# Dense experts of a two-layer transformer: weight loads, semaphores and loops of one stage rewritten

## The chip, the cores and the metric

The kernel runs on one core of a Trainium2 chip. The metric is device time in microseconds (us), median of several runs. Engines: PE (TensorE, matmuls), ACT (ScalarE), DVE (VectorE), POOL (GpSimd), SP (SyncE, which here only issues transfers).

## What is computed

Two layers of cross attention, each followed by an expert layer, over x of 2048 x 256 in float32. The stage in question is the first expert layer, with eight experts of 256 x 256 and 256 slots each:

```
probs = softmax(x @ Wr + br); gate = max(probs); idx = argmax(probs)
pos   = place of the row among those of its expert; kept if pos < C (= 256)
expert_in[e, c] = gate * x            # for the row with place c in expert e
h   = relu(expert_in @ W1[e] + b1[e])
eo  = h @ W2[e] + b2[e]
out = gate * eo[idx, pos]
```

## The kernel before

The program is a row of stages, each in a block of its own that ends with a barrier of all engines: prepare, attention of layer 0, router, experts, gather, attention of layer 1, head experts (`program`, L2325). The router writes the gated rows into `slots_in` in HBM with indirect transfers of POOL (L727) and waits for them; `experts` reads `slots_in`, 256 rows per expert, and writes `slots_out`; gather reads that back with indirect transfers (L1098).

`experts` (L921) goes over eight experts with every buffer twice (`b` is 0 or 1), in a hardware loop of three turns with two experts each and then two experts written out (`both`, L955). The engines meet through semaphores:

- SP (L963) first issues b2 of all experts, broadcast over 128 partitions (L978, 1 MB). Then per expert: a wait for `hidden`, which frees rows and W1 of two experts before; the rows (L970) and W1 (L972), both counted on `first_in[b]`; a wait for `made`; W2 (L974) and b1 as a column (L976, 256 elements of 4 B), both on `second_in[b]`.
- PE (L1020): `turn` waits for `first_in` and transposes the rows (L1026, f_pT). Per expert: wait for `xsT_ready`; W1 matmuls (L1034, f_ph); `turn` of the next expert; wait for `hT_ready` and `second_in`; W2 matmuls (L1044, f_pe).
- DVE (L1003): wait for b2; copy of f_pT to f_xsT (L1007), one expert ahead; addition of b2 to f_pe into f_eo (L1014).
- ACT (L992): ReLU with b1 from f_ph to f_hT (L998).
- POOL (L982): store of f_eo (L986), then a wait until it has landed, which frees f_eo for DVE.

`hold` (L58) is a wait with an increment of a semaphore behind it. `m.work` are four buffers of 128 x 2 x 512, which the router uses for its division (L646) and the second layer later on. A load with columns out of order also stands elsewhere: L2106 loads 16 x 128 biases as columns, 2048 elements of 4 B, in one transfer. After gather, POOL clears all semaphores that were taken since the last clearing, with one range operation (L100).

## Time and profile before

| | |
|---|---|
| median of 3 runs | 1421.56 us (1419.52 to 1421.77) |
| profiled execution, its own time | 1418.21 us |
| its span in the trace | 1416.6 us |
| PE busy | 1125.1 us (79%) |
| DVE, ACT, POOL busy | 838.4, 802.4, 287.2 us |
| mean granted clock of PE | 0.893 of full speed |
| 438 to 446 us: PE busy, clock, DMA share | 1.11 us, 0.50, 0.86 |
| 446 to 487 us: PE busy, clock, DMA share | 36.22 us, 0.93, 0.56 |

The stage of the dense experts lies between 437.4 and 490.9 us of the span. Times in the trace are counted from the span's start. Busy times of PE are modelled from pipelined matmuls. A float32 matmul of the source shows as two in the trace (64 for 32 at L1034). "idle before <- X" in the timeline is the time for which the engine had nothing to do and what ended it. The granted clock is 0.50 at 1.2 GHz and 1.00 at 2.4 GHz.

### The profile page before, as it was taken

Reading aid. Unit: us, or ns where it says so; the run is one execution under the profiler, and the core shown is the slowest. Engines: PE = TensorE matmul, PEld = TensorE weight load, DVE = VectorE, ACT = ScalarE, POOL = GpSimd, SP = SyncE. Lnnn points to the kernel's source line nnn. Section 1 sums busy time; section 2 is a strip of 40 time slices with the busy share of each in tenths; the row PEclk is TensorE's granted clock in tenths of the full one; section 3 lists DMA queues with packets and bytes.
Section 4 is the critical chain, followed back from the end, with each engine's and each line's share of the span. In section 5 each row is a group of like instructions: output and inputs, shape, how many; then the busy total and the mean of one; then the engine's idle time right before and its main releaser. Section 6 shows DMA issues by size and latency. Waiting matters only on the chain. (4 is left out here: it accounts for less than half of the span.)

```text
span 1416.6 us, 19028 instructions
## 1 busy us (share of the span) xinstructions
PE 1125.1 (79%) x6706; PEld 383.0 (27%) x6708; DVE 838.4 (59%) x1251; ACT 802.4 (57%) x1299; POOL 287.2 (20%) x360
## 2 busy tenths in 40 slices
PE   6675888888354633688898999999988899988887
PEld 4452121211333511222332223323221122222212
DVE  3545776763460335567778887697414566666654
ACT  3541576767010111154575675676777888887685
POOL 3100001100332140122233241253250101105100
PEclk9887899989686966587999999999998999999998
DMA  7864234421504514242432233222009909060550
GB/s 218 245 204 100 63 95 104 107 75 43 179 32 128 159 27 152 80 117 52 113 87 63 56 82 71 58 58 47 16 19 208 189 13 220 21 134 1 134 127 16
DMA packets 109271, 138.63 MB, mean 98 GB/s; under 512 B 27765, under 2 KB 91294, under 8 KB 104950
## 3 DMA queue, kind: packets, MB, share of 16 engines
q1 hardware_dynamic: 102070, 122.87, 34.4%
q0 software_dynamic: 7104, 14.53, 4.1%
q8 instruction: 54, 0.88, 0.3%
q14 instruction: 43, 0.35, 0.1%
HBM read 99.24 MB, written 40.51 MB: 99 GB/s over the span
## 5 line engine op out<-in xcount | busy, mean ns | idle before, releaser
L1864 ACT ACTIVATE t_prob<-t_s 128x512 f32<-128x512 f32 (+4 forms) x848 | 419.4, 564 | 209.4 <-PE t_s L1987 206.6
L1912 DVE TENSOR_REDUCE t_part_max<-t_m 128x2 f32<-128x1024 f32 (+3 forms) x448 | 440.4, 1031 | 148.4 <-PE t_m L2045 99.3
L2211 ACT ACTIVATE x_hm<-x_pu,x_b 128x1024 f32<-128x1024 f32 x256 | 271.3, 1111 | 59.7 <-PE x_pu L2264 59.7
L2005 PE MATMUL t_o<-t_prob,t_vo 128*32 128x512 f32 (+4 forms) x1696 | 216.7, 584 | 8.1 <-ACT t_prob L1864 4.2
L2264 PE MATMUL x_pu<-x_h,x_w 32*128 32x512 f32 x1024 | 150.7, 659 | 30.1 <-ACT x_hm L2211 26.6
L1987 PE MATMUL t_s<-q,k 98*128 98x512 bf16 (+8 forms) x592 | 170.6, 373 | 4.4 <-ACT t_prob L1864 4.1
L2236 DVE SCALAR_TENSOR_TENSOR x_we<-x_pe,x_b,x_wb 128x512 f32<-128x512 f32 x120 | 89.9, 749 | 114.0 <-PE x_pe L2275 113.8
L2275 PE MATMUL x_pe<-x_hm,x_w 128*32 128x512 f32 x1024 | 140.0, 619 | 6.1 <-DVE x_we L2236 4.9
L2045 PE MATMUL t_m<-k,q 48*128 48x512 bf16 (+4 forms) x640 | 111.2, 366 | 38.0 <-PEq L101 18.5
L2242 DVE TENSOR_TENSOR x_acc<-x_acc,x_we 128x512 f32<-128x512 f32 x120 | 93.7, 781 | 4.1
L1987 PE MATMUL t_s<-q,fast_k 99*128 99x512 bf16 (+3 forms) x256 | 80.9, 403 | 3.4 <-ACT t_prob L1864 3.2
L2264 PEld LDWEIGHTS x_pu<-x_h,x_w 32*128 32x128 f32 x1024 | 41.1, 187 | 132.3 <-ACT x_hm L2211 120.8
L2045 PEld LDWEIGHTS t_m<-k,q 48*128 48x128 bf16 x640 | 29.4, 94 | 167.0 <-DVE t_part_max L1912 101.3
L1987 PEld LDWEIGHTS t_s<-q,k 98*128 98x128 bf16 (+2 forms) x592 | 47.4, 101 | 98.7 <-ACT t_prob L1864 63.0
L2045 PE MATMUL t_m<-fast_k,q 49*128 49x449 bf16 x256 | 46.4, 397 | 34.4 <-DVE t_part_max L1912 10.9
L1849 POOL TENSOR_SCALAR_AFFINE_SELECT t_prob<-t_prob 128x512 f32<-128x512 f32 (+1 forms) x52 | 33.1, 638 | 125.6 <-ACT t_prob L1864 125.6
L2005 PEld LDWEIGHTS t_o<-t_prob,t_vo 128*32 128x32 f32 (+1 forms) x1696 | 34.2, 109 | 75.2 <-issue 53.3
L1823 POOL COPY t_vo<-v 128x192 f32<-128x192 f32 (+1 forms) x32 | 18.8, 589 | 170.5 <-PE t_o L2005 170.4
L2275 PEld LDWEIGHTS x_pe<-x_hm,x_w 128*32 128x32 f32 x1024 | 20.5, 109 | 106.5 <-ACT x_hm L2211 82.7
L627 PE MATMUL g_pa<-ident,g_xn 128*128 128x128 f32 x32 | 7.3, 423 | 48.7 <-DVE g_xn L561 48.7
L1872 ACT COPY t_neg_rows<-t_s 32x128 bf16<-32x128 bf16 x32 | 8.1, 252 | 66.8 <-PE t_s L2015 66.5
L998 ACT ACTIVATE f_hT<-f_ph,f_b 128x256 f32<-128x256 f32 x16 | 6.7, 471 | 61.9 <-PE f_ph L1034 61.9
(240 smaller groups left out, 1079.5 us busy)
## 6 DMA issues: line engine op xcount, KB each, us to landing
x_wb<-w_t SPq DMA_DIRECT2D x128, 256.0 KB, 13.0
sums<-t_osb SPq DMA_DIRECT2D x32, 256.0 KB, 2.6
q<-q_first SPq DMA_DIRECT2D x64, 96.0 KB, 2.3
q<-q_other SPq DMA_DIRECT2D x64, 96.0 KB, 2.4
k_other<-a_parts SPq DMA_DIRECT2D x12, 384.0 KB, 4.2
f_w<-in_L_ffn_W SPq DMA_DIRECT2D x16, 256.0 KB, 3.4
a_mraw<-in_mask_Bx1xSxS_bk POOLq DMA_DIRECT2D x4, 800.5 KB, 7.0
k_first<-a_parts SPq DMA_DIRECT2D x12, 256.0 KB, 3.3
```

The source lines that it names most:

```text
L1823: nc.gpsimd.tensor_copy(vo[l % 2][:, lo:hi, :, 0:DH], m.v[layer][:, lo:hi, at].rearrange("p k (h r) -> p k h r", r=DH)).then_inc(s.v_in, 1)
L1849: nc.gpsimd.affine_select(out=late, in_=late, compare_op=ALU.is_ge, fill=0.0, base=0, pattern=[[0, HU], [1, P]], channel_multiplier=-1).th ...
L1864: nc.scalar.activation(prob[w % path.pbufs][0:rows, h, c:], scores[r % RING][0:rows, c:], ACT.Exp, scale=DH ** -0.5).then_inc(s.ring_free, 1)
L1912: nc.vector.tensor_reduce(part_max[:, :, pair, t, part], mx[g % 2][:, :, 0:end - c], AXIS.X, ALU.max).then_inc(s.taken, 1)
L1987: last = nc.tensor.matmul(ps, k[path.turn[u] % path.kslots][whole, h, at:at + rows], q[u % QSLOTS][whole, h, c:], start=True, stop=not pat ...
L2005: last = nc.tensor.matmul(out[32 * head:32 * head + 32, c:], vo[path.turn[u] % 2][0:rows, kt, head, :], prob[w % path.pbufs][0:rows, h, c: ...
L2045: last = nc.tensor.matmul(mx[g % 2][:, par, 0:end - c], q[u % QSLOTS][rows, 2 * par + pair, t * P:(t + 1) * P], k[path.turn[u] % path.kslo ...
L2211: nc.scalar.activation(hm[n % HB][:], pu[n % RING][:], ACT.Gelu, bias=hw.b1[:, e:e + 1]).then_inc(active, 1)
L2236: V.scalar_tensor_tensor(out=weighed_[e % 2][:] if e else to[:], in0=pe_[:], scalar=hw.b2[:, e:e + 1], in1=wb[c][:, e, :], op0=ALU.add, op ...
L2242: V.tensor_tensor(to[:], to[:], weighed_[e % 2][:], ALU.add).then_inc(summed, 1)
L2264: last = nc.tensor.matmul(to, hw.w1[a * HD:(a + 1) * HD, e, :], hw.h[a * HD:(a + 1) * HD, i, c, :], start=True, stop=True)
L2275: last = nc.tensor.matmul(pe_[a * HD:(a + 1) * HD, :], hw.w2[:, e, :], hm[(2 * g + a // 2) % HB][:, a % 2 * TB:(a % 2 + 1) * TB], start=Tr ...
```

## The change

The function `experts` is rewritten; nothing outside of it is touched.

- The hardware loops go; each engine's work is written out for eight experts, with constants as wait values.
- W1 of all experts has a buffer of its own (`w1`, 16 KB per partition); W2 of all experts lies in `m.work`. Each expert's two weight transfers count on a semaphore of its own (`w_in[e]`), which PE waits for ahead of L1034. SP no longer waits for a free weight buffer.
- The rows count on `xs_in[e % 2]`, which alone the transposes wait for. They are issued in the order: rows 0, W1 0, b1, W2 0, b2, rows 1, W1 1, W2 1, W1 2, W2 2, W1 3, W2 3, rows 2, W1 4, W2 4, rows 3 and so on; rows e wait for the transposes of expert e - 2.
- b1 of all experts comes in two transfers of 128 x 8 elements of 4 B, for which ACT waits once. b2 is waited for on DVE behind the first copy.
- POOL waits for its stores only at the end; DVE waits for the store of two experts before. The initial increments of semaphores go; ACT, DVE and PE have waits for the readers of the buffers that they write (`wait` skips a value of zero or less).

```diff
 def experts(nc, m, d):
 
     with ExitStack() as ctx:
-        def sb(name, shape, dt):
+        def sb(name, shape, dt=FP32):
             return ctx.enter_context(nc.sbuf_tensor("f_" + name, shape, dt))
 
         def sem(name):
             return m.semaphore(nc, "f_" + name)
 
         SC = CAP // P
-        w1, w2, b1, xs, xsT, hT, eo, pT, ph, pe_ = [], [], [], [], [], [], [], [], [], []
-        b2 = sb("b2", [P, E1, D], FP32)
-        for b in range(2):
-            w1.append(sb(f"w1{b}", [P, DC, D], FP32))
-            w2.append(sb(f"w2{b}", [P, DC, D], FP32))
-            b1.append(sb(f"b1{b}", [P, DC], FP32))
...
-        first_in = [sem(f"first_in{b}") for b in range(2)]
-        second_in = [sem(f"second_in{b}") for b in range(2)]
-        stored = [sem(f"stored{b}") for b in range(2)]
+        xs, xsT, hT, eo = ([sb(f"{n}{b}", shape) for b in range(2)] for n, shape in (
+            ("xs", [P, SC, D]), ("xsT", [P, DC, CAP]), ("hT", [P, DC, CAP]), ("eo", [P, SC, D])))
+        pT, ph, pe_ = ([ctx.enter_context(nc.psum_tensor(f"f_{n}{b}", [P, 2 * CAP], FP32)) for b in range(2)]
+                       for n in ("pT", "ph", "pe"))
+        w1, b1, b2 = sb("w1", [P, E1, DC, D]), sb("b1", [P, E1, DC]), sb("b2", [P, E1, D])
+        w2 = [m.work[e // 2][:, e % 2, :].rearrange("p (c n) -> p c n", c=DC) for e in range(E1)]
+        b1_in, b2_in = sem("b1_in"), sem("b2_in")
+        w_in = [sem(f"w_in{e}") for e in range(E1)]
+        xs_in, stored = ([sem(f"{n}{b}") for b in range(2)] for n in ("xs_in", "stored"))
         turned, xsT_ready, hidden, hT_ready, made, copied = (
             sem("turned"), sem("xsT_ready"), sem("hidden"), sem("hT_ready"), sem("made"), sem("copied"))
-        eo_free, b2_in = sem("eo_free"), sem("b2_in")
         block = ctx.enter_context(nc.Block())
-
-        def weights(name, e):
-            return d[name].rearrange("e k n -> (e k) n")[bass.ds(e * D, D), :].rearrange("(k p) n -> p k n", p=P)
-
-        def both(eng, body):
-
-            with eng.Fori(0, E1 // 2 - 1) as p:
-                for b in range(2):
-                    body(p, b, p * 2 + b)
-            for b in range(2):
-                body(E1 // 2 - 1, b, E1 - 2 + b)
 
         @block.sync
         def _(sp):
-            sp.sem_inc(hidden, 2)
-            sp.sem_inc(made, 2)
-
...
+            def weights(name, e):
+                return d[name].rearrange("e k n -> (e k) n")[e * D:(e + 1) * D, :].rearrange("(k p) n -> p k n", p=P)
+
+            def rows_of(e):
+                wait(sp, turned, e - 1)
+                sp.dma_start(xs[e % 2][:], d["slots_in"][e * CAP:(e + 1) * CAP, :].rearrange("(k p) n -> p k n", p=P)
+                             ).then_inc(xs_in[e % 2], 16)
+
+            for e in range(E1):
+                if e < 2:
+                    rows_of(e)
+                sp.dma_start(w1[:, e], weights("L0_ffn_W1", e)).then_inc(w_in[e], 16)
+                if e == 0:
+                    with nc.allow_non_contiguous_dma(reason="biases as columns"):
+                        for k in range(DC):
+                            sp.dma_start(b1[:, :, k], d["L0_ffn_b1"][:, k * P:(k + 1) * P].rearrange("e p -> p e")
+                                         ).then_inc(b1_in, 16)
+                sp.dma_start(w2[e], weights("L0_ffn_W2", e)).then_inc(w_in[e], 16)
+                if e == 0:
+                    sp.dma_start(b2[:].rearrange("p e n -> p (e n)"), d["L0_ffn_b2"].rearrange("(o e) n -> o (e n)", o=1)
+                                 .to_broadcast([P, E1 * D])).then_inc(b2_in, 16)
+                if e >= 3:
+                    rows_of(e - 1)
+            rows_of(E1 - 1)
 
         @block.gpsimd
         def _(pool):
-            def body(p, b, e):
+            for e in range(E1):
                 hold(pool, copied, e + 1, m.passed)
-                pool.dma_start(d["slots_out"][bass.ds(e * CAP, CAP), :].rearrange("(k p) n -> p k n", p=P), eo[b][:]
-                               ).then_inc(stored[b], 16)
-                hold(pool, stored[b], 16 * (p + 1), eo_free)
-            pool.sem_inc(eo_free, 2)
-            both(pool, body)
+                pool.dma_start(d["slots_out"][e * CAP:(e + 1) * CAP, :].rearrange("(k p) n -> p k n", p=P), eo[e % 2][:]
+                               ).then_inc(stored[e % 2], 16)
+            for b in range(2):
+                pool.wait_ge(stored[b], 16 * (E1 // 2))
 
         @block.scalar
         def _(act):
-            def body(p, b, e):
-                act.wait_ge(hidden, e + 3)
-                act.wait_ge(second_in[b], (p + 1) * (16 * 2))
+            act.wait_ge(b1_in, 16 * DC)
+            for e in range(E1):
+                act.wait_ge(hidden, e + 1)
+                wait(act, made, e - 1)
                 for k in range(DC):
-                    ins = nc.scalar.activation(hT[b][:, k, :], ph[b][:, k * CAP:(k + 1) * CAP], ACT.Relu,
-                                               bias=b1[b][:, k:k + 1])
+                    ins = nc.scalar.activation(hT[e % 2][:, k, :], ph[e % 2][:, k * CAP:(k + 1) * CAP], ACT.Relu,
+                                               bias=b1[:, e, k:k + 1])
                 ins.then_inc(hT_ready, 1)
-            both(act, body)
 
         @block.vector
         def _(dve):
-            def take(b, e):
+            def take(e):
                 dve.wait_ge(turned, e + 1)
-                nc.vector.tensor_copy(xsT[b][:].rearrange("p k c -> p (k c)"), pT[b][:]).then_inc(xsT_ready, 1)
-
-            def body(p, b, e):
-                if not (isinstance(e, int) and e == E1 - 1):
-                    take(1 - b, e + 1)
-                dve.wait_ge(made, e + 3)
-                dve.wait_ge(eo_free, e + 1)
-                nc.vector.tensor_tensor(eo[b][:], pe_[b][:].rearrange("p (k c) -> p k c", k=SC),
-                                        b2[:, bass.ds(e, 1), :].to_broadcast([P, SC, D]), ALU.add).then_inc(copied, 1)
+                wait(dve, hidden, e - 1)
+                nc.vector.tensor_copy(xsT[e % 2][:].rearrange("p k c -> p (k c)"), pT[e % 2][:]).then_inc(xsT_ready, 1)
+
+            take(0)
             dve.wait_ge(b2_in, 16)
-            take(0, 0)
-            both(dve, body)
+            for e in range(E1):
+                if e + 1 < E1:
+                    take(e + 1)
+                dve.wait_ge(made, e + 1)
+                wait(dve, stored[e % 2], 16 * (e // 2))
+                nc.vector.tensor_tensor(eo[e % 2][:], pe_[e % 2][:].rearrange("p (k c) -> p k c", k=SC),
+                                        b2[:, e:e + 1, :].to_broadcast([P, SC, D]), ALU.add).then_inc(copied, 1)
 
         @block.tensor
         def _(pe):
-            def turn(p, b):
-                pe.wait_ge(first_in[b], (p + 1) * (16 * 2))
+            def turn(e):
+                pe.wait_ge(xs_in[e % 2], 16 * (e // 2 + 1))
+                wait(pe, xsT_ready, e - 1)
                 for k in range(DC):
                     for j in range(SC):
-                        last = nc.tensor.transpose(pT[b][:, k * CAP + j * P:k * CAP + (j + 1) * P],
-                                                   xs[b][:, j, k * P:(k + 1) * P], m.ident[:])
+                        last = nc.tensor.transpose(pT[e % 2][:, k * CAP + j * P:k * CAP + (j + 1) * P],
+                                                   xs[e % 2][:, j, k * P:(k + 1) * P], m.ident[:])
                 last.then_inc(turned, 1)
 
-            def body(p, b, e):
+            turn(0)
+            for e in range(E1):
                 pe.wait_ge(xsT_ready, e + 1)
+                pe.wait_ge(w_in[e], 32)
+                wait(pe, hT_ready, e - 1)
                 for k in range(DC):
                     for c in range(DC):
-                        last = nc.tensor.matmul(ph[b][:, k * CAP:(k + 1) * CAP], w1[b][:, c, k * P:(k + 1) * P],
-                                                xsT[b][:, c, :], start=c == 0, stop=c == DC - 1)
+                        last = nc.tensor.matmul(ph[e % 2][:, k * CAP:(k + 1) * CAP], w1[:, e, c, k * P:(k + 1) * P],
+                                                xsT[e % 2][:, c, :], start=c == 0, stop=c == DC - 1)
                 last.then_inc(hidden, 1)
-                if not (isinstance(e, int) and e == E1 - 1):
-                    turn(p + b, 1 - b)
+                if e + 1 < E1:
+                    turn(e + 1)
                 pe.wait_ge(hT_ready, e + 1)
-                pe.wait_ge(second_in[b], (p + 1) * (16 * 2))
+                wait(pe, copied, e - 1)
                 for j in range(SC):
-                    to = pe_[b][:, j * D:(j + 1) * D]
+                    to = pe_[e % 2][:, j * D:(j + 1) * D]
                     for c in range(DC):
-                        last = nc.tensor.matmul(to, hT[b][:, c, j * P:(j + 1) * P], w2[b][:, c, :],
+                        last = nc.tensor.matmul(to, hT[e % 2][:, c, j * P:(j + 1) * P], w2[e][:, c, :],
                                                 start=c == 0, stop=c == DC - 1)
                 last.then_inc(made, 1)
-            turn(0, 0)
-            both(pe, body)
 
 
 def gather(nc, m, d, causal):
```

## Rows read from the trace of the kernel before

**Rows 1.** Waits of the stage: who waited for what, us in total, times, longest

```profile
PE f_pT L1026 <- DMA f_w<-in_L_ffn_W: 26.7, 1, 26.7
PE f_pe L1044 <- ACT f_hT L998: 3.6, 8, 0.9
```

**Rows 2.** Timeline of the head: start, length, engine, line, operation [idle before]

```profile
437.41 0.35 SPq L978 DMA_DIRECT2D f_b<-in_L_ffn_b  x1
438.21 0.40 SPq L970 DMA_DIRECT2D f_xs<-slots_in  x1
438.71 0.42 SPq L972 DMA_DIRECT2D f_w<-in_L_ffn_W  x1
...
444.14 1.11 PE L1026 MATMUL f_pT<-ident,f_xs 128*128 128x128 f32 x4 [26.66 <-DMA f_w<-in_L_ffn_W]
...
446.11 3.78 PE L1034 MATMUL f_ph<-f_xsT,f_w 128*128 128x256 f32 x8 [0.85 <-DVE f_xsT L1007]
...
449.68 1.06 PE L1026 MATMUL f_pT<-ident,f_xs 128*128 128x128 f32 x4
...
450.90 2.36 PE L1044 MATMUL f_pe<-f_w,f_hT 128*128 128x256 f32 x8 [0.16 <-ACT f_hT L998]
```

**Rows 3.** Timeline of later experts and of the stage's end

```profile
453.10 1.89 PE L1034 MATMUL f_ph<-f_xsT,f_w 128*128 128x256 f32 x8
...
454.83 0.60 PE L1026 MATMUL f_pT<-ident,f_xs 128*128 128x128 f32 x4
...
455.92 1.99 PE L1044 MATMUL f_pe<-f_w,f_hT 128*128 128x256 f32 x8 [0.49 <-ACT f_hT L998]
...
460.66 1.99 PE L1044 MATMUL f_pe<-f_w,f_hT 128*128 128x256 f32 x8 [0.25 <-ACT f_hT L998]
...
479.34 1.99 PE L1044 MATMUL f_pe<-f_w,f_hT 128*128 128x256 f32 x8 [0.49 <-ACT f_hT L998]
...
483.99 1.99 PE L1044 MATMUL f_pe<-f_w,f_hT 128*128 128x256 f32 x8 [0.93 <-ACT f_hT L998]
486.03 0.69 DVE L1014 TENSOR_TENSOR f_eo<-f_pe,f_b 128x512 f32<-128x512 f32 x1 [3.96 <-PE f_pe L1044]
487.33 0.71 POOL L986 DMA_DIRECT2D slots_out<-f_eo  x1 [3.36 <-DVE f_eo L1014]
490.91 0.38 SPq L1079 DMA_DIRECT2D g_bq<-in_L_xattn_bq  x1
```

**Rows 4.** Landing of transfers of rows (L970), then of W1 and W2

```profile
DMA to landing us min/median/max: 2.8/3.1/5.4
...
DMA to landing us min/median/max: 2.6/3.4/5.7
```

**Rows 5.** Window of the stage's first packets

```profile
438.50:439.00 0.50, 0.00 (x0) 0.00 (x0) 0.00 (x0) 0.00 (x0) 0.00 (x0) 0.50 0.76 262
```

**Rows 6.** DMA packets in 440 to 441, 441.5 to 443.5, 444.5 to 446.5

```profile
DMA packets 51, 0.42 MB, mean 418 GB/s; under 512 B 0, under 2 KB 0, under 8 KB 0
...
DMA packets 644, 0.62 MB, mean 311 GB/s; under 512 B 37, under 2 KB 644, under 8 KB 644
...
DMA packets 831, 0.71 MB, mean 357 GB/s; under 512 B 135, under 2 KB 831, under 8 KB 831
```

**Rows 7.** Packets of L2106 in 936 to 936.5, and its landing

```profile
DMA packets 898, 0.00 MB, mean 7 GB/s; under 512 B 898, under 2 KB 898, under 8 KB 898
...
DMA to landing us min/median/max: 3.0/3.0/3.0
```

**Rows 8.** The range operation that clears semaphores (L100)

```profile
L100 POOLq EVENT_SEMAPHORE_RANGE_CLEAR  x2: 391/471/551, 360.0 to 574.6; - x2
```

**Rows 9.** Windows: length, busy us (PE, PEld, DVE, ACT, POOL), clock, DMA share, GB/s

```profile
387.00:388.00 1.00, 0.91 (x2) 0.82 (x3) 0.04 (x1) 0.00 (x0) 0.92 (x2) 0.50 0.54 193
...
390.00:391.00 1.00, 1.00 (x6) 0.83 (x5) 1.00 (x3) 0.00 (x0) 0.56 (x1) 0.88 0.54 194
...
451.50:452.00 0.50, 0.50 (x3) 0.47 (x2) 0.00 (x0) 0.00 (x0) 0.00 (x0) 0.81 0.62 180
```

More of the change, by code:

```diff
@@ L930, in experts @@
         SC = CAP // P
-        w1, w2, b1, xs, xsT, hT, eo, pT, ph, pe_ = [], [], [], [], [], [], [], [], [], []
-        b2 = sb("b2", [P, E1, D], FP32)
-        for b in range(2):
-            w1.append(sb(f"w1{b}", [P, DC, D], FP32))
-            w2.append(sb(f"w2{b}", [P, DC, D], FP32))
-            b1.append(sb(f"b1{b}", [P, DC], FP32))
-            xs.append(sb(f"xs{b}", [P, SC, D], FP32))
-            xsT.append(sb(f"xsT{b}", [P, DC, CAP], FP32))
-            hT.append(sb(f"hT{b}", [P, DC, CAP], FP32))
-            eo.append(sb(f"eo{b}", [P, SC, D], FP32))
-            pT.append(ctx.enter_context(nc.psum_tensor(f"f_pT{b}", [P, DC * CAP], FP32)))
-            ph.append(ctx.enter_context(nc.psum_tensor(f"f_ph{b}", [P, DC * CAP], FP32)))
-            pe_.append(ctx.enter_context(nc.psum_tensor(f"f_pe{b}", [P, SC * D], FP32)))
@@ L950, in experts @@
         block = ctx.enter_context(nc.Block())
-        def weights(name, e):
-            return d[name].rearrange("e k n -> (e k) n")[bass.ds(e * D, D), :].rearrange("(k p) n -> p k n", p=P)
-        def both(eng, body):
-            with eng.Fori(0, E1 // 2 - 1) as p:
-                for b in range(2):
-                    body(p, b, p * 2 + b)
-            for b in range(2):
-                body(E1 // 2 - 1, b, E1 - 2 + b)
         @block.sync
         def _(sp):
-            sp.sem_inc(hidden, 2)
-            sp.sem_inc(made, 2)
-            def body(p, b, e):
-                hold(sp, hidden, e + 1, m.passed)
-                sp.dma_start(xs[b][:], d["slots_in"][bass.ds(e * CAP, CAP), :].rearrange("(k p) n -> p k n", p=P)
-                             ).then_inc(first_in[b], 16)
-                sp.dma_start(w1[b][:], weights("L0_ffn_W1", e)).then_inc(first_in[b], 16)
-                hold(sp, made, e + 1, m.passed)
-                sp.dma_start(w2[b][:], weights("L0_ffn_W2", e)).then_inc(second_in[b], 16)
-                with nc.allow_non_contiguous_dma(reason="a bias as a column"):
-                    sp.dma_start(b1[b][:], d["L0_ffn_b1"].rearrange("e n -> (e n)")[bass.ds(e * D, D)]
-                                 .rearrange("(k p) -> p k", p=P)).then_inc(second_in[b], 16)
-            sp.dma_start(b2[:].rearrange("p e n -> p (e n)"), d["L0_ffn_b2"].rearrange("(o e) n -> o (e n)", o=1)
-                         .to_broadcast([P, E1 * D])).then_inc(b2_in, 16)
-            both(sp, body)
@@ L1028, in turn @@
                 last.then_inc(turned, 1)
-            def body(p, b, e):
+            turn(0)
+            for e in range(E1):
                 pe.wait_ge(xsT_ready, e + 1)
+                pe.wait_ge(w_in[e], 32)
+                wait(pe, hT_ready, e - 1)
                 for k in range(DC):
                     for c in range(DC):
-                        last = nc.tensor.matmul(ph[b][:, k * CAP:(k + 1) * CAP], w1[b][:, c, k * P:(k + 1) * P],
-                                                xsT[b][:, c, :], start=c == 0, stop=c == DC - 1)
+                        last = nc.tensor.matmul(ph[e % 2][:, k * CAP:(k + 1) * CAP], w1[:, e, c, k * P:(k + 1) * P],
+                                                xsT[e % 2][:, c, :], start=c == 0, stop=c == DC - 1)
```

## The prediction, made before the changed kernel was run

> **What bounds the kernel now.** The expert stage stands between two barriers, so what it saves at its end should be saved by the whole kernel, unless something later is short. I read four views of it, in this order. First, who waited for whom: the longest wait of PE in the stage is its first transposes, which waited for a weight transfer (26.7 us, most of it the router's end), and then only small waits for ACT [rows 1]. Second, the timeline of the head: the stage's first transfer is issued at 437.41, PE's first transpose starts at 444.14, so 6.73 us pass with no engine at work [rows 2]. The reader should see the order of issue: b2 (1 MB), rows of expert 0, W1 of expert 0; the first transposes start only when W1 has landed too, since rows and W1 share a semaphore. Third, the timeline of the later experts: L1044 of one expert to L1044 of the next is 4.65 us, or 4.74 over a loop's edge, and 33.09 us for all seven (450.90 to 483.99) [rows 2, 3]. That period is the chain L1034, ACT's ReLU, L1044; the transposes of the next expert fill most of ACT's time and PE idles for 0.49 us of it [rows 3]. Transfers are not what bounds the later experts. Last, the end: from the last L1044 to the next stage's first issue are 6.92 us (483.99 to 490.91) [rows 3].
>
> **The change, term by term.** Times are of the one profiled execution: 1418.21 us (span 1416.6 and 1.61 around it), 3.35 under the median of 1421.56. I take the difference off both.
>
> *First transposes.* b2 no longer goes ahead of the rows, and the wait is for the rows alone. A transfer of rows lands 3.1 us (median) or 2.8 (fewest) after its issue [rows 4]; with an empty queue ahead of it I take 2.9. Issued where b2 was, at 437.41, expert 0's rows are there at 440.3, against 444.14 now. The two semaphore increments ahead of it on SP go too; I count nothing for them.
>
> *First L1034.* It comes 1.97 us after the transposes (444.14 to 446.11) [rows 2], so at 442.3. W1 of expert 0 is issued 0.5 us after the rows (438.21 to 438.71 now), at 437.9, and lands 3.4 us later in the median, 5.7 at most [rows 2, 4]: 441.3, so 1.0 us of cover; at the worst it costs 1.3. b2 is no longer waited for ahead of this copy on DVE; it is waited for behind it, ahead of the next copy.
>
> *Second transposes.* L1034 takes until 3.57 us after its start (446.11 to 449.68) [rows 2], so PE wants expert 1's rows at 445.9. They are now issued seventh, behind rows 0, W1, two transfers of b1, W2 and b2. The first packets of the stage move at 438.5, 1.1 us behind the first issue [rows 5]. The queue is worked in its order: 1.8 us or more after the rows' issue the DMA engines still moved only packets of over 2 KB, b2's [rows 6]. So I add up: a 256 KB transfer at 0.62 MB in 2 us is 0.84 us, at 0.71 MB in 2 us 0.73 us [rows 6]; I take 0.77. b2 moves at 0.42 MB per us, 2.5 us. b1 is new in its form: 2048 packets of 4 B, in two transfers. A transfer of 2048 such packets (L2106) moved 898 in half a us, so some 1.2 us, and landed in 3.0 us [rows 7]. The end of expert 1's rows is then 438.5 + 2 x 0.77 + 1.2 + 0.77 + 2.5 + 0.77 = 445.3, and it lands about 1.1 us after its last packet (2.9 less 1.1 and 0.77): 446.4. PE idles 0.5 us. From these transposes to L1044 are 1.22 us (449.68 to 450.90) [rows 2], so L1044 of expert 0 starts at 447.6, **3.3 us sooner** than now. The others have cover: b1 is there at 442.3 and W2 at 443.1 for 446.2 and 447.6, b2 at 445.6 for DVE's second copy at 447.5; each of them costs what it is later than that. Were rows 1 in time, it would be 3.8 us.
>
> *Third transposes.* The rows of expert 2 are issued behind W1 and W2 of experts 1, 2 and 3, six transfers more: 445.3 + 7 x 0.77 = 450.7, landed at 451.8. SP's wait ahead of it is for the first transposes (done by 441.5) and costs nothing. PE wants them 2.20 + 1.73 us after L1044 of expert 0 (450.90 to 453.10 to 454.83) [rows 2, 3], at 451.5. The 0.3 us late lie inside the 0.49 in which PE waits for ACT anyway: no cost, but this is the term with least cover. From there on rows are issued two transposes ahead, over 9 us, and weights three experts ahead.
>
> *Steady part.* The order on PE is kept, and so is the chain; new waits (W, and old readers of the double buffers) are for things done a period before. They are queued behind nothing late. Unrolling takes the two loop edges' 0.09 us each: 5.02 + 6 x 4.65 = 32.92 for 33.09, so **0.17 us**. The Trainium skill (Runtime: NRT & Kernel Launch, Instruction fetch mechanics) says that a taken branch to a page outside the fetch window stalls for a fetch, and prefers full unrolling; by that the sum would grow by a fetch for each edge, which no row prices. The trace does not agree here: an edge costs 0.09 us.
>
> *End.* The last store is issued 0.6 us after DVE's result and lands as before; POOL waits for both stores at the end instead of after each. The stores were no bound; the last one was released by DVE, not by the store ahead. I count 0, with 0 to 0.6 as bounds. Six semaphores more are cleared in one range operation that takes 391 to 551 ns for whatever range it has [rows 8]: under 0.1 us. Weights in the work buffers cost nothing: router has ended, gather doesn't use them.
>
> *Clock.* The first L1034 ran at half the clock; the rise came 5.6 us after its start (at 451.7) [rows 9]. In the router it came at 390.2, 3.1 us after PE's restart near 387.1 [rows 9]. I take it as moving with the work, 0. If it comes as early as in the router, 2.5 us of half-clock work less, 1.25 us saved. If it comes one expert later, one L1034 and one set of transposes more run slow: 3.57 - 1.73 and 1.06 - 0.60, 2.3 us lost [rows 2, 3].
>
> **Sum:** 3.3 + 0.17 = 3.45 us, 1418.21 to 1414.8, and the median from 1421.56 to 1418.1.
>
> **Rivals.**
> - *More than that.* Rows 1 in time (3.8), loop edges, and the clock early (1.25): 5.2 us, 1416.4. For it: 0.73 us per transfer in the later row, and b1's two transfers overlap their neighbours. Chance 0.16.
> - *The queue only moved.* b1, b2 and eight weight transfers now stand ahead of rows that PE needs. With 0.92 us per transfer (0.84 and 10% more, since packets of 4 B stall the queue where one such transfer stood in it), rows 1 land at 447.0 and rows 2 at 453.4: L1044 of expert 1 follows 0.7 us later (0.6 of transposes and 0.1) at 454.1, against 455.92 now; with 0.17, a gain of 2.0 us, 1419.6. Not to be told from no change. Against it: 0.71 MB in 2 us where weights and rows moved [rows 6]. Chance 0.20.
> - *The clock rises one expert later.* Gain 3.45 - 2.3 = 1.15, 1420.4. PE starts sooner but now in two short pieces with idle between. The Trainium skill (TensorE: Matmul & The Clock Gate, HAM oscillation) says that a gap of PE for a DMA can hold or send the clock back; by it the 0.5 us at 446 counts against this change. The trace has PE idle 0.85 us ahead of L1034 and still saw the rise; it can't show the rest. Chance 0.08.
> - *Slower: rows starve behind weights.* Same place as above, the rows of expert 2, eleventh of the 256 KB transfers: they land at 438.5 + 3.7 + 11t + 1.1, and L1044 of expert 1 starts 0.7 us later. It breaks even with 455.92 at t = 1.08 us (243 GB/s), and is 2.9 us slower at t = 1.36 (193 GB/s), 1424.5. For it: a lull between small packets and weights pulled the rate to 0.62 MB in 2 us even now [rows 6]. Against: no row of loads is that slow. Chance 0.06.
> - That the change does not do what it says: I see no hidden order; SP has no wait ahead of the first thirteen transfers. It is in the second rival.
>
> **The numbers.** A measurement of this kernel can tell about 0.2% (2.8 us) from no change. My case (gain 2.9 to 4.2 us) has 0.50. Faster by over 0.2%: 0.50 + 0.16 = 0.66. Within: 0.20 + 0.08 = 0.28. Slower: 0.06. The range leaves out the slower case and the far ends of the others: from 5.2 us plus 1.0 of spread between the runs shown, 1415.4, to a gain of 0.4, between the last two rivals, 1421.2.
>
> **What would show it.** First transposes at 440.3 and waiting for the rows' transfer; second transposes at 446.4, with a DMA named ahead of them; L1044 of expert 0 near 447.6; six periods of 4.65; b1's packets between W1 and W2 for about 1.2 us; the last store at 483.7; everything after shifted by the same 3.4 us. I am wrong if the second or third transposes start over 1 us later than said, if a period of the steady part is off 4.65 by over 0.1, if the clock rises elsewhere than in L1044 of expert 0, or if gather and the attention behind it change their length.

## The result and the profile after

The changed kernel takes 1407.67 us (median of 7 runs, 1404.95 to 1414.47); the kernel before, run beside it on the same chip, 1419.52 (7 runs, 1416.97 to 1424.38). The ratio is 0.9917, with an interval of 0.9892 to 0.9943: 11.9 us faster, where 3.45 were forecast. Lines of the changed kernel stand 10 lower behind the stage.

The timeline of the stage in the changed kernel (start, length, engine, line, operation, idle before):

```profile
436.38 0.36 SPq L951 DMA_DIRECT2D f_xs<-slots_in  x1
...
438.44 1.30 SPq L963 DMA_DIRECT2D work<-in_L_ffn_W  x1
439.28 1.12 PE L1015 MATMUL f_pT<-ident,f_xs 128*128 128x128 f32 x4 [22.32 <-DMA f_xs<-slots_in]
440.30 0.43 SPq L951 DMA_DIRECT2D f_xs<-slots_in  x1
...
442.54 3.38 PE L1026 MATMUL f_ph<-f_xsT,f_w 128*128 128x256 f32 x8 [2.14 <-DMA work<-in_L_ffn_W]
...
445.80 0.66 PE L1015 MATMUL f_pT<-ident,f_xs 128*128 128x128 f32 x4
...
446.91 1.99 PE L1036 MATMUL f_pe<-work,f_hT 128*128 128x256 f32 x8 [0.45 <-ACT f_hT L987]
...
451.05 0.66 PE L1015 MATMUL f_pT<-ident,f_xs 128*128 128x128 f32 x4 [0.42 <-DMA f_xs<-slots_in]
451.56 1.78 PE L1036 MATMUL f_pe<-work,f_hT 128*128 128x256 f32 x7
...
479.46 1.99 PE L1036 MATMUL f_pe<-work,f_hT 128*128 128x256 f32 x8 [0.93 <-ACT f_hT L987]
...
486.45 0.37 SPq L1069 DMA_DIRECT2D g_bq<-in_L_xattn_bq  x1
```

Against [rows 2, 3]: the stage lasts 50.07 us from its first issue to that of gather (436.38 to 486.45), in place of 53.50 (437.41 to 490.91). These 3.43 us are the forecast's. PE's idle 6.73 us at the head became 2.90, and the seven periods are 4.65 each (446.91 to 479.46).

So some 8 of the 11.9 us are not in the stage. Two profiled executions alone can't say where they are: the same kernel's runs spread by some 4 us (standard deviation 4.1 over 29 runs of the kernel before). But one chain is late in all traces of the kernel before and in none of the changed kernel. It is in the second attention. Four times in it, POOL stores the inverses of the softmax sums (32 KB), waits until they have landed, loads them back, and multiplies; PE projects the product. The late one is the second of these four, 352 us past gather's first issue. It is called store 2 below, and the next one, about 480 us past gather's first issue, store 3.

The kernel before, timelines of POOL and PE, and the DMA packets of 842 to 847:

```profile
842.64 0.56 POOL L1275 DMA_DIRECT2D inverses<-w_sums  x1 [9.48 <-DVE w_sums L1395]
846.06 0.62 POOL L1284 DMA_DIRECT2D work<-sums  x1 [2.86 <-DMA inverses<-w_sums]
...
854.47 2.34 POOL L1288 TENSOR_TENSOR work<-work 128x1024 f32<-128x1024 f32 x1 [6.02 <-DMA work<-inverses]
...
856.96 2.87 PE L1343 MATMUL t_m<-wo,work 128*128 128x256 f32 x8 [2.15 <-POOL work L1288]
...
q8 instruction: 1, 0.02, 1.4%
...
inverses<-w_sums POOLq DMA_DIRECT2D x1, 32.0 KB, 3.1
```

The changed kernel, the same views:

```profile
836.26 0.56 POOL L1265 DMA_DIRECT2D inverses<-w_sums  x1 [9.49 <-DVE w_sums L1385]
838.29 0.62 POOL L1274 DMA_DIRECT2D work<-sums  x1 [1.47 <-DMA inverses<-w_sums]
...
846.20 2.35 POOL L1278 TENSOR_TENSOR work<-work 128x1024 f32<-128x1024 f32 x1 [5.52 <-DMA work<-inverses]
...
848.70 1.97 PE L1333 MATMUL t_m<-wo,work 128*128 128x256 f32 x8 [0.28 <-POOL work L1278]
...
inverses<-w_sums POOLq DMA_DIRECT2D x1, 32.0 KB, 1.7
```

The reader should see four things. The store lands in 3.1 us before and in 1.7 after. In the 5 us around it before, one packet of 16 KB (0.02 MB) moved in queue q8, of the kind "instruction": it is a piece of an engine's code; after, there is none. (MB and share of the 16 DMA engines stand behind the queue's name.) From the store's issue to the multiplication are 11.83 us before and 9.94 after, and PE idles 2.15 us ahead of the projection, not 0.28. Then the granted clock falls to 0.50 in the kernel before, 0.9 us into the projection and for 3.4 us, and stays at 1.00 in the changed one. These are windows of 3 us within 6 us of the projection's start, of before and of after (columns as in [rows 9]):

```profile
858.00:861.00 3.00, 3.00 (x10) 1.30 (x8) 1.14 (x2) 0.16 (x1) 0.00 (x0) 0.50 0.00 0
```

```profile
851.00:854.00 3.00, 3.00 (x18) 1.72 (x19) 1.52 (x2) 1.04 (x3) 0.63 (x1) 1.00 0.00 0
```

The queue is that of PE's code: idle instructions on PE move its packets, as shown under "Code". In the kernel before, 20 of them lie between the first and the last of the four stores, 127 recorded matmuls of PE apart in the mean (97 to 195; each is two instructions with its weight load), or 22 us (14.5 to 42.5). The Trainium skill (Runtime: NRT & Kernel Launch, Instruction fetch mechanics) says that code comes in blocks of 16 KiB, 256 instructions, through a DMA queue of the sequencer's own, and the traces agree: each packet is of 16,384 B, and 256 idle instructions put the packets back where they were (c10 below). The rewritten stage has other code (eight experts written out for four), so every later packet comes at another place in the work: with the kernel before, one starts 0.9 us behind the issue of store 2, and with the changed kernel the nearest is 8.9 us off.

### The profile page after: what moved, and what is told of

It is laid out like the page before. It is cut to its first block and busy times, and to the rows that moved or that the text cites. A ratio compares the mean times of both kernels' runs of the same rounds, so it can differ in the third digit from the quotient of the medians.

```text
span 1403.8 us, 18881 instructions
## 1 busy us (share of the span) xinstructions
PE 1116.0 (80%) x6708; PEld 381.1 (27%) x6708; DVE 838.3 (60%) x1251; ACT 802.5 (57%) x1299; POOL 286.7 (20%) x360
```

## The experiments

The kernels ran in groups, each on one chip beside runs of the kernel before. "Difference" is that of the means within the group, with one standard error; ratios have 95% intervals. The numbers of the padded kernels are explained under "Code".

| kernel | median us (runs) | ratio | difference us |
|---|---|---|---|
| before again (c1) | 1420.18 (12) | 0.9999 (0.9972 to 1.0026) | +0.8 +-1.8 |
| changed again (c2) | 1409.76 (10) | 0.9937 (0.9911 to 0.9962) | -8.7 +-1.3 |
| changed, delay 1.8 us (c3) | 1408.33 (8) | 0.9931 (0.9900 to 0.9962) | -9.3 +-1.8 |
| changed, delay 3.5 us (c4) | 1414.93 (12) | 0.9968 (0.9945 to 0.9992) | -4.3 +-1.4 |
| before, PE +144 (c9) | 1414.94 (12) | 0.9961 (0.9936 to 0.9987) | -5.5 +-1.3 |
| before, PE +256 (c10) | 1420.74 (12) | 1.0016 (0.9992 to 1.0041) | +1.8 +-1.4 |
| changed, PE +112 (c11) | 1408.32 (12) | 0.9938 (0.9916 to 0.9960) | -10.3 +-1.4 |
| changed, rows early (c12) | 1413.53 (12) | 0.9964 (0.9942 to 0.9986) | -6.8 +-1.2 |
| changed, PE +62 (c13) | 1412.16 (12) | 0.9935 (0.9910 to 0.9961) | -10.0 +-1.4 |
| before, PE +64 (c14) | 1417.68 (12) | 0.9984 (0.9960 to 1.0008) | -4.3 +-1.2 |
| before, head only (c15) | 1420.86 (12) | 0.9999 (0.9973 to 1.0024) | -0.9 +-1.6 |
| changed, rows in turn (c16) | 1411.74 (12) | 0.9936 (0.9911 to 0.9961) | -10.0 +-1.2 |
| changed, PE +72 (c17) | 1420.33 (12) | 1.0003 (0.9978 to 1.0028) | 0.0 +-1.4 |
| changed, PE +78 (c18) | 1413.67 (12) | 0.9964 (0.9940 to 0.9987) | -6.5 +-1.4 |

The kernel before had medians of 1419.26 (29 runs, beside c1 to c4), 1419.44 (11, c5 to c8), 1418.42 (35, c9 to c12), 1421.75 (35, c13 to c16) and 1420.76 (23, c17 and c18).

### Again, and with a delay

c1 and c2 are the two kernels unchanged. c3 and c4 are the changed kernel, held at the stage's end; c3 clears half the region of c4:

```
+            for b in range(2):
+                dve.wait_ge(stored[b], 16 * (E1 // 2))
+            nc.vector.memset(w1[:, 0:8], 0.0)          # c3: w1[:, 0:4]
```

> The kernel before, unchanged, as a control. The changed kernel's stage of dense experts became 3.43 us shorter (53.50 to 50.07), as forecast, but the whole kernel 11.85 us. Theory A (the draw of the clock): the rest comes from stretches of half clock that fall elsewhere in each execution, so two executions of the same kernel differ by as much; then this trace has its stretches at other places than the first trace of this kernel, ratio 1.000, and single times spread over 1417 to 1424. Theory B (something fixed by the kernel): the stretches stand at the same instructions in every execution of this kernel, among them those near 857.9 and the one at the last projections near 1404.0; ratio 1.000 as well.

> The changed kernel, unchanged, as a control. Both theories: ratio near 0.992 to the kernel before. A: this trace has its half-clock stretches elsewhere than the first trace of the changed kernel (974.5, 1268.0, 1309.0), and the ratio over more runs drifts towards 0.9976 (3.43 us). B: the same stretches at the same instructions, and the ratio stays at 0.992.

> The changed kernel with 1.76 us more between its experts and gather (DVE clears a half of the W1 buffer once both stores have landed); nothing else differs. A (the draw of the clock decides): 1.76 us plus or minus the spread, 1409.4 against 1407.7. B (the times of the later stages against the clock's own rhythm decide, and these are fixed by the kernel): the later stages meet the half-clock stretches differently, and the time is off 1409.4 by more than 2 us. C (something in the code of the stage makes the later stages faster, clock apart): 1409.4, and the later stages stay as short as in the changed kernel, 917.3 us from gather's first issue to the end.

> The same with 3.52 us of delay, which brings gather to within 0.1 us of where the kernel before has it, in kernel time. A: 1411.2. B: the later stages fall on the clock's rhythm as in the kernel before, so nearly all of the 11.85 us goes: 1418 to 1420. C: 1411.2, with later stages as short as in the changed kernel (917.3 us against 925.7 in the kernel before).

The gain stands: 8.7 us on this chip. In the c4 trace the stage is 53.96 us long, as in the kernel before, and yet the kernel is 4.3 us faster. Its median, 1414.93, is over the 1411.2 of A and C and under the 1418 to 1420 of B; but against c2 on the same chip its mean is 4.4 +-1.6 us higher, which is the delay and no more. So the moment at which gather starts is not what makes the surplus; something behind the stage is faster by itself. c3's stage is 1.8 us over the changed kernel's, and that doesn't show in its time, whose error is as large.

### Where the surplus lies

c5 and c6 end after the stage, c7 and c8 after the second attention. What follows is left out, and m.x is stored as it stands, so that the output is not the reference's:

```
-        gather(nc, m, d, causal)        # c5, c6: these and all below
...
-        head_experts(nc, m, d, hw, tail)        # c7, c8: this alone
+        leave(nc, m, d)        # stores m.x and waits for it
```

> The kernel before, ended after the dense experts (gather, second attention and head experts left out; the sum after the router is stored instead, so the output is not the reference's). It gives the time up to the end of the stage over many executions: about 490.9 + 8 for the store. The whole kernels differ by 9.5 us over all executions so far (1419.3 to 1409.8), the stage in the traces by 3.2. Theory C1 (the stage or what stands ahead of it is worth the 9.5 us in executions that no trace has caught): this is 9 us over the same cut of the changed kernel. Theory C2 (stages behind the experts are faster in the changed kernel): 3.4 us over it.

> The changed kernel, ended at the same place. C1: 9 us under the same cut of the kernel before. C2: 3.4 us under it, and its stage 50.1 to 50.5 us long as in the traces.

> The kernel before, ended after the second attention (head experts left out, the unfinished sum stored). About 1064 + 5. C1: 9 us over the same cut of the changed kernel, as at the first cut. C2 with gather or attention as the place: 9 us over it where the first cut has 3.4. C2 with the head experts as the place: 3.4 here too.

> The changed kernel, ended at the same place. Differences to the same cut of the kernel before as said there: 9, 9 or 3.4 us.

Up to the stage's end the medians are 500.22 and 496.83 us (5 runs each): 3.4, the forecast; the means are 2.7 +-1.1 apart. Up to the second attention's end the medians are 1080.23 and 1069.31 (6 each): 10.9, the means 10.1 +-1.6 apart. The surplus arises in gather or the second attention. The traces of c7 and c8 show the same pair: store 2 landed in 3.0 us with a code packet 0.8 us behind its issue, and in 1.7 us with none near.

### Code

The padded kernels have N further instructions on PE, satisfied waits, ahead of gather's loop, where PE has nothing to do (it idles 32.73 us ahead of its first matmul there in the kernel before). They cost nothing that shows, and move each later code packet N instructions ahead in the work (the waits are written twice as often, since two go into one instruction):

```
+            pe.sem_inc(pad, 1)
+            for _ in range(2 * (N - 1)):
+                pe.wait_ge(pad, 1)
             with pe.Fori(0, NB // 2) as p:
```

> The kernel before with 144 further instructions that do nothing (satisfied semaphore waits) at the head of gather's block on TensorE, where TensorE is idle for some 50 us. It moves every later 16 KB piece of TensorE's code (256 instructions) by 144 instructions, so that the code fetches of the second attention come where the changed kernel has them. Theory F (the extra 8 us come from where the code fetches fall against the small stores of the closing chains): the store of inverses some 352 us past gather's first issue lands in 1.7 us and not 3.1, the half-clock stretch at +367 is gone, median 1412 to 1415, that is 5 to 7 us below the 1419.3 of before. Theory G (the gain past the stage comes from something else in the stage's rewriting, such as data, other engines' code, or the semaphores): 1418.5 to 1420.5 and fetches moved without effect.

> The same with 256 such instructions, which is one whole 16 KB piece of code, so that the later fetches fall where they fell in the kernel before. Theory F: 1419.3 +-1.2, the inverses store at +352 lands in 3.1 us as in before. A rival in which any further instructions ahead of the attention help (a later arrival, a rest for TensorE): as the kernel with 144.

> The changed kernel with 112 such instructions at the same place, which brings TensorE's code fetches back to where the kernel before has them in the second attention. Theory F: the store of inverses at +352 lands in about 3 us, and the time is 1414 to 1417, i.e. only the stage's 3.4 us stay of the gain. Theory G: 1408 to 1411, as the changed kernel.

> The changed kernel with 62 idle instructions at the head of gather's block on TensorE; the one with 112 had its code fetch 3.1 us ahead of the inverses store at +352, and 50 instructions fewer should put it 0.5 to 1.2 us behind the store's issue. Theory F: that store lands in about 3 us, a half-clock stretch follows at +367 or so, and the time is 1411.5 to 1415. Theory G: 1408 to 1411 all the same.

> The kernel before with 64 idle instructions: code fetches 5 us earlier than in before, off the stores at +352 and +480 (fetches at about 347 and 474). Theory F: the inverses stores land in 1.7 us, time 1413 to 1416, as with 144. If 144 was merely a lucky place: 1418 to 1421.

> The changed kernel with 72 idle instructions at the head of gather's block on TensorE: fetch 1.2 us behind the issue of the store of inverses at +352, landing 2.7 to 3.3 us, a half-clock stretch at about +367. Theory F: 3 to 6 us over the changed kernel, that is 4 to 7 us below the kernel before beside it, where c11 and c13 were 10 below. Theory G (the place of the fetches is not what counts): 9 to 11 below. If the fetch misses the store again (landing 1.7), 9 to 11 below by both.

> The same with 78 instructions: fetch 0.6 us behind the store's issue. Theory F: landing 2.7 to 3.3 us, 4 to 7 us below the kernel before. Theory G: 9 to 11 below.

The landing of stores 2 and 3, and the start of the nearest packet of PE's code, counted from the store's issue (us, from each trace):

| trace | store 2 lands in | code packet at | store 3 lands in | code packet at |
|---|---|---|---|---|
| before; c1; c10 | 3.1; 3.1; 3.3 | +0.9; +1.1; +0.9 | 3.2; 2.9; 2.9 | +0.8; +0.8; +0.9 |
| c7; c15 | 3.0; 3.4 | +0.8; +0.8 | 2.7; 3.3 | +0.6; +0.8 |
| changed; c2; c3; c4 | 1.7 | +8.9 to +9.5 | 1.7 | +9.9 to +10.6 |
| c8; c12; c16 | 1.7 | +8.9 to +9.3 | 1.7 | +9.4 to +10.7 |
| c9 (before +144) | 1.7 | -5.4 | 1.7 | -10.7 |
| c14 (before +64) | 1.7 | -4.7 | 1.7 | -3.7 |
| c11 (changed +112) | 1.7 | -3.2 | 2.8 | +0.5 |
| c13 (changed +62) | 1.7 | +1.9 | 1.7 | +4.7 |
| c17 (changed +72) | 3.2 | +0.8 | 1.7 | +3.2 |
| c18 (changed +78) | 2.8 | +0.8 | 1.7 | +1.7 |

In all 18 traces that have the stage and the attention, these two stores land in 2.7 to 3.4 us where a packet starts 0.5 to 1.1 us behind their issue, and in 1.7 everywhere else. (The first store of the four lands in 2.2 to 2.6 us, and in 4.2 in c11, where a packet starts 2.0 us behind its issue; the fourth lands in 8.2 to 9.6, with or without a packet near.) c11 and c13 were meant to hit store 2 and missed it, on either side of it, and kept the whole gain. c11 hit store 3 instead and lost nothing by it, so the loss goes with store 2. c17 hit store 2, with both PE and POOL as in the kernel before:

```profile
840.36 0.56 POOL L1269 DMA_DIRECT2D inverses<-w_sums  x1 [9.49 <-DVE w_sums L1389]
843.86 0.62 POOL L1278 DMA_DIRECT2D work<-sums  x1 [2.94 <-DMA inverses<-w_sums]
...
852.31 2.33 POOL L1282 TENSOR_TENSOR work<-work 128x1024 f32<-128x1024 f32 x1 [6.05 <-DMA work<-inverses]
...
854.79 2.58 PE L1337 MATMUL t_m<-wo,work 128*128 128x256 f32 x8 [2.26 <-POOL work L1282]
...
q8 instruction: 1, 0.02, 1.7%
...
inverses<-w_sums POOLq DMA_DIRECT2D x1, 32.0 KB, 3.2
```

And c9, which took it off the store in the kernel before:

```profile
844.08 0.56 POOL L1279 DMA_DIRECT2D inverses<-w_sums  x1 [9.49 <-DVE w_sums L1399]
846.11 0.62 POOL L1288 DMA_DIRECT2D work<-sums  x1 [1.47 <-DMA inverses<-w_sums]
...
856.73 1.97 PE L1347 MATMUL t_m<-wo,work 128*128 128x256 f32 x8 [0.48 <-POOL work L1292]
```

The means of the differences, by stage and by packet (one standard error of each is about 1 us):

| | packet on store 2 | packet off it |
|---|---|---|
| stage as before | +1.3 (c1, c10) | -4.9 (c9, c14) |
| changed stage | -3.3 (c17, c18) | -10.1 (first run, c2, c11, c13) |

Moving the packet is worth 6.2 us with the old stage and 6.8 with the new, with the computation and its order the same. c4, with its stage as long as the old one and the packet off, agrees with c9 and c14 (-4.3). 256 instructions, a whole block, change nothing (+1.8 +-1.4), so it is the place and not the padding. Two of the expectations of size were missed: c17 was to lie 4 to 7 us below the kernel before, and lost the whole gain; c14's median was to be 1413 to 1416, and is 1417.68, though it is 4.3 us under the kernel before beside it. c18 lost less (3.6 us) than c17 (10.1), though both hit.

More than half of the 6 to 7 us can be read in the traces, by the time from the issue of store 2 to that of store 3:

| | us from store 2 to store 3 | half clock in between |
|---|---|---|
| packet on store 2: before, c1, c10, c7, c15, c17, c18 | 126.9, 127.1, 128.1, 127.0, 128.9, 127.1, 128.8 | from 13.9 to 15.7 us behind store 2, for 3.4 us (longer in c15) |
| packet off it: the other 11 traces | 123.5 to 124.2 | none |

The means are 127.7 and 123.8 us, and no trace lies between: 3.9 us go here. 1.9 of them are the multiplication that comes later (11.83 for 9.94), and 3.4 us at half clock can take up to 1.7 more. From gather's first issue to store 2 the two groups don't differ (352.7 and 352.4 us in the mean), nor from store 3 to the fourth store (136.8 both).

The second place is the end of the kernel. There five of the six full-length traces with a hit (all but c18) run the last projections at half clock, and one of the ten without a hit (c2; c9 has a shorter stretch there). The last 15 us of the kernel before, then of the changed one, then of c17:

```profile
1401.60:1416.60 15.00, 8.60 (x24) 5.20 (x24) 3.57 (x6) 0.43 (x1) 0.00 (x0) 0.58 0.11 36
```

```profile
1388.80:1403.80 15.00, 7.59 (x45) 3.50 (x40) 5.71 (x8) 3.74 (x4) 0.00 (x0) 1.00 0.10 35
```

```profile
1403.40:1418.40 15.00, 8.60 (x24) 5.20 (x24) 3.52 (x6) 0.39 (x1) 0.00 (x0) 0.57 0.11 36
```

Clock 0.58 and 0.57 against 1.00: the 16 matmuls of the last two projections take 634 ns each in place of 379, 4.1 us together. From the fourth store to the end are 312.9 to 313.2 us in the six traces that end so (310.9 in c15), and 305.9 to 308.6 in the ten others.

But this end is not fixed by the packet's place: one kernel shows both (the changed kernel ends at full clock in its first trace and at half clock in c2). Each execution's mean granted clock is on record, and it tells the two ends apart: 0.892 or 0.893 in the six traces with an end at half clock, 0.899 to 0.906 in the ten others. Sorted at 0.8975, the low clock is that of 68 of the 133 executions of the kernel before that ran beside the others, of 30 of the 60 of c1, c10, c15, c17 and c18, and of 36 of the 109 of the kernels with the packet off store 2. Within one kernel the two kinds are 6.2 +-0.3 us apart. So this end gives 0.18 x 6.2 = 1.1 us of the difference, an estimate. A fit with a term for each chip, each kernel and the low clock gives 5.4 +-0.6 us for moving the packet (4.9 to 5.4 by where the clocks are sorted). Of these the 3.9 between stores 2 and 3 are located; where the rest is, at most 1.5, and whether the packet's place or chance makes the low clock rarer, stays open. The kernels cut ahead of this place (c7, c8) differ by 10.1 +-1.6 us without it.

This draw is also a large part of c17 against c18: nine of c17's twelve executions have the low clock and three of c18's, which makes 3.1 of their 6.5 us.

### The stage's own terms

c12 gives expert 0's W2 a semaphore of its own, for which PE waits ahead of W2's matmuls alone, and issues rows 1 ahead of b1. c16 is c12 with each later expert's rows ahead of that expert's weights:

```
-                if e < 2:
-                    rows_of(e)
+                if e == 0:                     # c16: if e != 1:
+                    rows_of(0)                 # c16: rows_of(e), none after W2
                 sp.dma_start(w1[:, e], ...).then_inc(w_in[e], 16)
                 if e == 0:
+                    rows_of(1)
...
-                sp.dma_start(w2[e], ...).then_inc(w_in[e], 16)
+                sp.dma_start(w2[e], ...).then_inc(w_in[e] if e else w2_in, 16)
```

> The changed kernel with expert 0's second weights on a semaphore of their own and the rows of expert 1 requested right behind W1 of expert 0, ahead of the biases. My theory of the stage's head (the first W1 matmuls at 442.54 waited 2.14 us for the second weights, which share their semaphore and stand behind two issues of b1): they start 1.3 to 2.0 us earlier, turn(1) 1.2 to 1.9 earlier, gather's first issue 1.0 to 1.8 us earlier after the stage's first issue (48.3 to 49.1 in place of 50.0), kernel 1406.5 to 1408.5 if what follows is only shifted. Rival: the first weights themselves land late, or b1 now keeps ScalarE waiting: the stage stays at 49.7 to 50.1.

> The changed kernel with expert 0's second weights on a semaphore of their own, rows 1 ahead of the biases, and from expert 2 on each expert's rows requested ahead of its weights. Theory: first second-layer matmuls at 9.35 after the first issue as in c12, all periods 4.65, so the stage is 48.7 to 49.3 (50.0 in the changed kernel, 50.7 in c12); kernel 1407.5 to 1410. Rival: SyncE's wait for turned(1) now holds the weights of experts 2 and 3 back so that a W1 matmul waits: stage 49.5 to 51.

PE's timeline in c12, whose first issue is at 435.52:

```profile
438.52 1.12 PE L1016 MATMUL f_pT<-ident,f_xs 128*128 128x128 f32 x4 [22.42 <-DMA f_xs<-slots_in]
440.42 3.46 PE L1027 MATMUL f_ph<-f_xsT,f_w 128*128 128x256 f32 x8 [0.78 <-DVE f_xsT L997]
...
444.87 1.99 PE L1039 MATMUL f_pe<-work,f_hT 128*128 128x256 f32 x8 [0.56 <-ACT f_hT L988]
447.25 1.97 PE L1027 MATMUL f_ph<-f_xsT,f_w 128*128 128x256 f32 x8 [0.39 <-DMA work<-in_L_ffn_W]
450.93 0.65 PE L1016 MATMUL f_pT<-ident,f_xs 128*128 128x128 f32 x4 [1.71 <-DMA f_xs<-slots_in]
451.42 0.81 PE L1039 MATMUL f_pe<-work,f_hT 128*128 128x256 f32 x3
```

The first W1 matmuls start 4.90 us after the first issue, against 6.16: the wait for W2 on a shared semaphore was real. The first L1039 is 9.35 after it, against 10.53. But the gain is gone one expert later. Rows of expert 2, issued at 443.73 behind the weights of experts 1 to 3, are there for 450.93, so that period is 6.55 us. The stage is 50.69 us, longer than the changed kernel's and outside the 48.3 to 49.1 expected. This is the forecast's rival of starving rows, at a price of 1.9 us, in a kernel that reaches the place sooner. c16, with rows ahead of their expert's weights, mends it: the first period is 5.09 and the stage 49.67, 0.4 us under the changed kernel and outside the 48.7 to 49.3 expected, since the clock rose later here (the first W1 matmuls took 3.78 us). Its time can't be told from the changed kernel's. c12's is 3 us over both, of which its trace explains 0.6 against the changed kernel. Against c11, on the same chip, it is 3.5 +-1.6; the rest stays open.

c15 is the kernel before with the head's part of the change alone (PE waits for `rows_in` ahead of the transposes and for `first_in` ahead of the W1 matmuls):

```
-                             ).then_inc(first_in[b], 16)
+                             ).then_inc(rows_in[b], 16)
...
-            sp.dma_start(b2...)                # ahead of the loop
+            body(0, 0, 0); sp.dma_start(b2...); body(0, 1, 1)
...
-            dve.wait_ge(b2_in, 16)
             take(0, 0)
+            dve.wait_ge(b2_in, 16)
```

> The kernel before, its loops kept, with three things of the change alone: rows on semaphores of their own, b2 requested behind expert 0's transfers, and VectorE's wait for b2 behind the first copy (SyncE's first two experts written out). TensorE's code grows by 3 instructions, so its fetches stay. Theory: the stage shortens from 53.5 to 50.2 to 51.0, first L1044 10.2 to 11.0 after the first issue; the kernel is at 1415.5 to 1417.5, that is the stage's own share and nothing behind it; the inverses store at +352 still lands in about 3 us. Rival: the written-out requests of all weights are what gives the 3.4 us: stage 52 to 53.5.

```profile
442.86 1.12 PE L1033 MATMUL f_pT<-ident,f_xs 128*128 128x128 f32 x4 [22.82 <-DMA f_xs<-slots_in]
...
444.84 3.78 PE L1042 MATMUL f_ph<-f_xsT,f_w 128*128 128x256 f32 x8 [0.87 <-DVE f_xsT L1014]
...
450.06 1.12 PE L1033 MATMUL f_pT<-ident,f_xs 128*128 128x128 f32 x4 [1.44 <-DMA f_xs<-slots_in]
```

Its stage is 51.51 us, 2.0 under the kernel before and not 2.5 to 3.3: the first W1 matmuls come at +4.82 as they should, but the rows of expert 1 are 1.44 us late behind b2. Its code packet still fell on store 2 (landing 3.4 us), and its time, 0.9 +-1.6 under the kernel before and over the 1415.5 to 1417.5 expected, agrees with 2.0 from the stage and nothing behind it, and can't be told from none.

## Why the prediction was wrong

**The step that failed** is the frame of the sum: that "what it saves at its end should be saved by the whole kernel", and that everything behind the stage is "shifted by the same 3.4 us". No term stood for what the new code's length does to the rest. The prediction took up instruction fetch once, for the loops' edges inside the stage, and left it there. What the runs showed in its place is a code packet of PE's, moved off a small store that POOL waits for, 352 us past the stage: 6.2 and 6.8 us by the two groups of kernels, of which 3.9 can be read in the traces between that store and the next, about 1.1 come with the clock at the kernel's end, and some 1.5 stay without a place. It was in the trace of the kernel before, as the store's 3.1 us and the packet in q8; a reader of the stage alone doesn't see it. With the 3.4 of the stage that makes about 10, against 10.1 over the four versions of the changed kernel with the packet off store 2. The first seven runs' 11.9 is the high end of this, by luck of the draw: c2, the same kernel, gained 8.7 +-1.3. From the table, the stage itself comes out at 4.6 to 5.2 +-1.4 us, so there may be another us behind it; this was not resolved.

**The stage's sum was right, 3.43 us for 3.45, but not all its terms; that it came so close is luck:** the first L1036 is 0.34 us later than forecast, the steady part 0.37 shorter, since the clock was up already in its first period (4.65 us, forecast at 5.02), and the end 0.07 longer.
- First transposes: 2.90 us after the first issue, as taken.
- First W1 matmuls: forecast at +4.9, measured at +6.16. The prediction gave W1 1.0 us of cover and overlooked that PE's wait is for both of the expert's weight transfers. W2 was issued 2.06 us after the rows, behind two issues of b1 that took 1.09 us.
- The clock: taken as moving with the work; it rose earlier, within L1026 (3.38 us in place of 3.78), and gave part of this back.
- Second transposes: forecast at +9.0, measured at +9.42, with the rows' transfer the last wait of PEld (0.29 us). First L1036: forecast at +10.19, measured at +10.53.
- Third transposes, "the term with least cover": PE waited 0.42 us for the rows of expert 2 and L1036 came on time, 4.65 after the one before. c12 shows how near that was.
- Steady part: 32.55 us for 32.92. End: 6.99 for 6.92.

**The rivals.** "More than that" had the sign but not the reason, and its 5.2 us are short by more than half. The other three fell: the queue did not cost a period, the clock did not rise later, and rows starved only in c12.

## What to carry to other kernels

Unrolling or padding one stage moves every later block of that engine's code, and so the moments at which 16 KB packets cross the DMA engines. Before a gain or a loss is put down to an edit, compare the landing of the small transfers that engines wait for, far behind the edit, and add a version that differs in the number of idle instructions alone. Where a kernel's executions fall into two kinds by their mean clock, compare within each kind, and time landmark to landmark (one store's issue to the next): this told 3.9 us clearly where whole times spread by 4. Where rows and weights share a queue, a transfer brought forward is paid for by the next one in the line: look one expert further on.

## What the runs showed of the hardware

- A code packet of 16 KB takes 0.9 to 1.6 us in the kernel before, and up to 2.0 in the other traces (c2). Where one started 0.5 to 1.1 us behind the issue of store 2 or 3 (32 KB), the store landed in 2.7 to 3.4 us, in place of 1.7. The Trainium skill (Runtime: NRT & Kernel Launch, Instruction fetch mechanics) calls the fetch hidden behind the issue of instructions. For the engine that runs the code no trace here speaks against it; for another engine's small transfer it is not. That the two share a DMA engine or its rings is argued, not shown.
- 256 idle instructions leave the packets where they were (+0.9 and +0.8 us behind stores 2 and 3) and the time too (+1.8 +-1.4 us); 64 or 144 take 4 to 6 us off.
- Ten idle instructions (62 and 72) moved the packet from 1.9 to 0.8 us behind the store, and the difference to the kernel before went from -10.0 to 0.0. Six more (78) left it at 0.8, and yet the time fell by 6.5 +-1.5 us, of which the draw of the clock makes 3.1; the rest is not explained.
- The kernel's end ran at half clock in some executions of every kernel, 68 of 133 of the kernel before by their mean clock, and such executions are 6.2 us longer. No run shows what decides it.
